# A paired weight load of 512 KB in two buffers, and a normalisation moved to its statistics

## The chip, the cores and the metric

The kernel runs as one program on the 8 NeuronCores of one Trainium2 chip, each core on its own half sequence with its own copy of all weights; the cores exchange nothing. A time is the device time, in microseconds, of the slowest of the eight cores. TensorE is PE in the views, VectorE is DVE, ScalarE is ACT, GpSimd is POOL, and SyncE is SP. DMAs are issued here from two engines: SP issues the weight loads of the feed-forward part, POOL issues everything else.

## What is computed

One pre-norm layer: x = x + attention(layernorm(x)), then x = x + ffn(layernorm(x)). The input is [4, 8192, 1024]; a core has 4096 tokens and a halo of 64 on both sides.

```
# attention: windows of 128 tokens every 64 tokens, 16 heads' width taken as ONE product of 1024
scores = einsum('bwqd,bwkd->bwqk', qw, kw) / sqrt(64);  attn = softmax(scores)
out    = overlap-add of attn @ vw, divided by how many windows cover a token;  out @ Wo + bo
# ffn (weights are ternary, each with a scale per output):
h = silu(tlin(x, w1)) * tlin(x, w2)         # 1024 -> 4096, twice
h = gelu(tlin(h, h1)); h = gelu(tlin(h, h2)) # 4096 -> 4096, twice
return tlin(h, w3)                           # 4096 -> 1024
```

## The kernel before

All instructions are written out in one list by Python; each engine takes its own in that order, and waits on semaphores. Whatever stands behind a waiting instruction on the same engine waits too.

**Setup.** POOL issues the loads of the attention weights (with a cast to bf16 on the way), the first four tiles of x, and then casts the feed-forward weights from float32 in DRAM to bf16 copies in DRAM (emit_conv, line 314): four jobs of 4096 KB (counted in bf16) for w1 and w2, and 18 more for h1, h2 and w3. The latter are issued two at a time at the start of each attention group.

**Attention** works in 17 groups g of 256 tokens (two tiles of 128; attn_group, line 582). A group computes: the output projection of the group before (wo_tile, its first tile ahead of the q and k projections and its second behind them), q and k, the scores and softmax of its windows (window_scores), v and shifted v (v_proj, vs_proj), the products with v (out_tile), and then the transposes of the normalised tiles of group g+1 (ln_transposes). At its end the two tiles of x for group g+2 are loaded (load_x) and their layer norm statistics are taken (ln_stats, line 375): on DVE two bn_stats, one bn_aggr and an addition of epsilon, then Ln and Exp on ACT, which give the reciprocal deviation. The normalisation itself (ln_norm, line 396; DVE, line 398: from a tile of x to lntm, two buffers) is issued one group later, after vs_proj of group g+1, and its result is read by the transposes a little further on. DVE's next work after the statistics is line 546 in wo_tile, which frees PSUM banks that the q projection needs; then DVE waits for POOL's addition (line 553).

**Feed-forward** has eight passes (ffn_pass, line 792): seven of four tiles (512 tokens) and a last one of five (640). A pass keeps its activations in SBUF and streams all weights from the bf16 copies. Its stages are w12 (lines 794 to 851: 32 output blocks oc, for each eight matmuls with w1 at line 810 and eight with w2 at line 824, then Silu on ACT and a product on DVE), h1 and h2 (lines 852 to 896: 32 blocks each of 32 matmuls at line 870), and w3 (line 909). For every oc of w12 SP loads a block of w1 and a block of w2, each [128, 1024] in bf16, 256 KB, into a ring of four buffers w12r (lines 798 and 802); a buffer is free when the eight matmuls that read it have ended. A block of h1, h2 or w3 is [128, 4096], 1024 KB, in a ring of two buffers wbig (line 861). Between w3 and the next pass the next pass's tiles are normalised and transposed (ffn_stage_a), the outputs are transposed back and stored (lines 936 to 955), and POOL reloads four tiles for the pass after (line 757).

Of the kernel before, what the change touches and what calls it, by code (L numbers as in the profile page):

```python
# [9 lines left out]
F32 = mybir.dt.float32  # L10
BF16 = mybir.dt.bfloat16
# [9 lines left out]
NT = TEXT // 128  # L21
NIC = D // 128
DH = 4096
NHC = DH // 128
# [131 lines left out]
def build_nc(trunc=None):  # L156
    nc = bass.Bass("TRN2", target_bir_lowering=False)
# [4 lines left out]
            for k in ("wq", "wk", "wv", "wo")}  # L162
# [6 lines left out]
    sh1_in = nc.dram_tensor("sh1", [128, NHC], F32, kind="ExternalInput").ap()  # L169
    sh2_in = nc.dram_tensor("sh2", [128, NHC], F32, kind="ExternalInput").ap()  # L170
    s3_in = nc.dram_tensor("s3", [128, NIC], F32, kind="ExternalInput").ap()
    w1b = nc.dram_tensor("w1b", [NHC, 128, NIC * 128], F32, kind="ExternalInput").ap()
    w2b = nc.dram_tensor("w2b", [NHC, 128, NIC * 128], F32, kind="ExternalInput").ap()
    h1b = nc.dram_tensor("h1b", [NHC, 128, NHC * 128], F32, kind="ExternalInput").ap()
    h2b = nc.dram_tensor("h2b", [NHC, 128, NHC * 128], F32, kind="ExternalInput").ap()
    w3b = nc.dram_tensor("w3b", [NIC, 128, NHC * 128], F32, kind="ExternalInput").ap()
    out_h = nc.dram_tensor("out", [TOWN, D], F32, kind="ExternalOutput").ap()
    w1s = nc.dram_tensor("w1s", [NHC, 128, NIC * 128], BF16).ap()
    w2s = nc.dram_tensor("w2s", [NHC, 128, NIC * 128], BF16).ap()
    h1s = nc.dram_tensor("h1s", [NHC, 128, NHC * 128], BF16).ap()  # L180
    h2s = nc.dram_tensor("h2s", [NHC, 128, NHC * 128], BF16).ap()
    w3s = nc.dram_tensor("w3s", [NIC, 128, NHC * 128], BF16).ap()
# [2 lines left out]
    ar = Arena(nc, nc.sbuf_bytes_remaining - 1024)  # L185
# [10 lines left out]
    id_f = ar.al("p_idf", [128, 128], F32)  # L196
    mv33 = ar.al("p_mv33", [128, 2 * NT], F32)
    rstd33 = ar.al("p_rstd33", [128, NT], F32)
    w12r = [ar.al(f"p_w12r{i}", [128, NIC * 128], BF16) for i in range(4)]
    wbig = [ar.al(f"p_wbig{i}", [128, NHC * 128], BF16) for i in range(2)]  # L200
    pmark = ar.mark()

# [50 lines left out]
    dv = Ev(ctx.enter_context(nc.semaphore("s_dv")))  # L253
# [4 lines left out]
    sd = DmaPool([Ev(ctx.enter_context(nc.semaphore(f"s_y{i}")))  # L258
                  for i in range(16)])
    E = sched.emit  # L260
# [11 lines left out]
    def cast_w(name, dst):  # L272
# [13 lines left out]
           inc=gd, inc_by=16)  # L286
# [15 lines left out]
    cast_w("wo", wo_s)  # L302

    conv_jobs = []
    for name, src, dst, nb, step in (("w1", w1b, w1s, NHC, 16),
                                     ("w2", w2b, w2s, NHC, 16),
                                     ("h1", h1b, h1s, NHC, 4),
                                     ("h2", h2b, h2s, NHC, 4),
                                     ("w3", w3b, w3s, NIC, 4)):
        for lo in range(0, nb, step):  # L310
            conv_jobs.append((name, src, dst, lo, min(lo + step, nb), step))
    conv_ev = {}
# [5 lines left out]
        conv_ev[(name, lo // step)] = ev  # L318

    for job in list(conv_jobs):  # L320
        if job[0] in ("w1", "w2"):
            emit_conv(job)
            conv_jobs.remove(job)

# [44 lines left out]

    norm_ev = [None] * NT  # L370
    tptile_ev = [None] * NT
    stats_er = [None] * NT
    stats_mv = [None] * NT

    def ln_stats(t):
        sl12 = st12[t % 2]
        mv = mvr[t % 4]
        rst = rstdr[t % 4]
        e1 = E("dv", lambda e, t=t, sl12=sl12: e.bn_stats(
            sl12[:, 0:6], xr[t % 7][:, 0:512]), waits=[xle[t]], inc=dv)  # L380
        e2 = E("dv", lambda e, t=t, sl12=sl12: e.bn_stats(
            sl12[:, 6:12], xr[t % 7][:, 512:1024]), waits=[e1], inc=dv)
        ea = E("dv", lambda e, mv=mv, sl12=sl12: e.bn_aggr(mv[:], sl12[:]),
               waits=[e2], inc=dv)
        ep = E("dv", lambda e, t=t, mv=mv: e.tensor_scalar_add(
            veps[t % 2][:], mv[:, 1:2], EPS), waits=[ea], inc=dv)
        el = E("ac", lambda e, t=t: e.activation(
            lnv[t % 2][:], veps[t % 2][:], AF.Ln, scale=1.0),
            waits=[ep], inc=ac)
        er = E("ac", lambda e, t=t, rst=rst: e.activation(  # L390
            rst[:], lnv[t % 2][:], AF.Exp, bias=0.0, scale=-0.5),
            waits=[el], inc=ac)
        stats_er[t] = er
        stats_mv[t] = (mv, rst)

    def ln_norm(t):
        mv, rst = stats_mv[t]
        norm_ev[t] = E("dv", lambda e, t=t, mv=mv, rst=rst: e.tensor_scalar(
            lntm[t % 2][:], xr[t % 7][:], mv[:, 0:1], rst[:],
            ALU.subtract, ALU.mult),  # L400
            waits=[stats_er[t], tptile_ev[t - 2] if t >= 2 else None], inc=dv)

    def ln_transposes(t, g, lnfm_war):
        last = None
# [177 lines left out]
    def attn_group(g):  # L582
# [102 lines left out]
                v_proj()  # L685
                transpose_upto(j - 1)
        vs_proj()
        if g + 1 <= 16:
            for t in ([2 * (g + 1), 2 * (g + 1) + 1] if g + 1 < 16 else [32]):
                ln_norm(t)  # L690
        lnfm_last_pe[g] = (pe, pe.n)
        transpose_upto(wjs[-1] - 1)
        if OTG[g]:
# [16 lines left out]
    sched.marks = {"setup": len(sched.items)}  # L710
    for t in (0, 1):
        ln_stats(t)
        ln_norm(t)
    evl = None
    for t in (0, 1):
        evl = ln_transposes(t, 0, None)
# [13 lines left out]
        E(en, None, waits=bar)  # L730

    zfree = {0: None, 1: None, 2: None, 3: None}
    w12_free = [None] * 4
    wbig_free = [None] * 2
    wbig_i = [0]
    xmr_free = [None] * 10
# [55 lines left out]
    def ffn_pass(p, tiles):  # L792
# [1 line left out]
        N0 = min(512, TP)  # L794
        stt_ev = None
        for oc in range(NHC):
            sl1, sl2 = (2 * oc) % 4, (2 * oc + 1) % 4
            d1 = E("sy", lambda e, oc=oc, sl=sl1: e.dma_start(
                out=w12r[sl][:], in_=w1s[oc]),
                waits=[conv_ev[("w1", oc // 16)], w12_free[sl1]],  # L800
                inc=sd, inc_by=16)
            d2 = E("sy", lambda e, oc=oc, sl=sl2: e.dma_start(
                out=w12r[sl][:], in_=w2s[oc]),
                waits=[conv_ev[("w2", oc // 16)], w12_free[sl2]],
                inc=sd, inc_by=16)
            z1 = Z[oc % 2]
            z2 = Z[2 + oc % 2]
            mm1 = mm2 = None
            for ic in range(NIC):
                mm1 = E("pe", lambda e, ic=ic, z1=z1, sl=sl1, N0=N0: e.matmul(  # L810
                    z1[:, 0:N0], w12r[sl][:, ic * 128:ic * 128 + 128],
                    flnfm[:, ic * TPMAX:ic * TPMAX + N0],
                    start=(ic == 0), stop=(ic == NIC - 1)),
                    waits=([d1, zfree[oc % 2]] if ic == 0 else []) +
                          ([flnfm_ev_c[ic]] if oc < 2 else []),
                    inc=(pe if (ic == NIC - 1 and TP <= 512) else None))
                if TP > 512:
                    mm1 = E("pe", lambda e, ic=ic, z1=z1, sl=sl1, TP=TP: e.matmul(
                        z1[:, 512:TP], w12r[sl][:, ic * 128:ic * 128 + 128],
                        flnfm[:, ic * TPMAX + 512:ic * TPMAX + TP],  # L820
                        start=(ic == 0), stop=(ic == NIC - 1)),
                        inc=(pe if ic == NIC - 1 else None))
            for ic in range(NIC):
                mm2 = E("pe", lambda e, ic=ic, z2=z2, sl=sl2, N0=N0: e.matmul(  # L824
                    z2[:, 0:N0], w12r[sl][:, ic * 128:ic * 128 + 128],
                    flnfm[:, ic * TPMAX:ic * TPMAX + N0],
                    start=(ic == 0), stop=(ic == NIC - 1)),
                    waits=([d2, zfree[2 + oc % 2]] if ic == 0 else []) +
                          ([flnfm_ev_c[ic]] if oc < 2 else []),
                    inc=(pe if (ic == NIC - 1 and TP <= 512) else None))  # L830
                if TP > 512:
                    mm2 = E("pe", lambda e, ic=ic, z2=z2, sl=sl2, TP=TP: e.matmul(
                        z2[:, 512:TP], w12r[sl][:, ic * 128:ic * 128 + 128],
                        flnfm[:, ic * TPMAX + 512:ic * TPMAX + TP],
                        start=(ic == 0), stop=(ic == NIC - 1)),
                        inc=(pe if ic == NIC - 1 else None))
            w12_free[sl1] = mm1
            w12_free[sl2] = mm2
            su = E("ac", lambda e, oc=oc, z1=z1, TP=TP: e.activation(  # L839
                usb[oc % 2][:, 0:TP], z1[:, 0:TP], AF.Silu,  # L840
                scale=s1_s[:, oc:oc + 1]),
                waits=[mm1, usb_free[oc % 2]], inc=ac)
            zfree[oc % 2] = su
            st = E("dv", lambda e, oc=oc, z2=z2, TP=TP: e.scalar_tensor_tensor(  # L844
                aT[:, oc * TPMAX:oc * TPMAX + TP], z2[:, 0:TP],
                s2_s[:, oc:oc + 1], usb[oc % 2][:, 0:TP], ALU.mult, ALU.mult),
                waits=[mm2, su, aT_last_pe[0] if oc == 0 else None], inc=dv)
            zfree[2 + oc % 2] = st
            usb_free[oc % 2] = st
            aT_ev_c[oc] = st  # L850
            stt_ev = st
# [151 lines left out]
def _host_inputs(L0_attn_x, L0_attn_Wq, L0_attn_bq, L0_attn_Wk, L0_attn_bk,  # L1003
# [14 lines left out]
    def blocked(wT, nb):  # L1018
        K = wT.shape[0]
        r = wT.reshape(K // 128, 128, nb, 128)  # L1020
        return np.ascontiguousarray(r.transpose(2, 1, 0, 3).reshape(nb, 128, K))
# [15 lines left out]
        "s1": colvec(L0_ffn_w1_s, NHC), "s2": colvec(L0_ffn_w2_s, NHC),  # L1037
        "sh1": colvec(L0_ffn_h1_s, NHC), "sh2": colvec(L0_ffn_h2_s, NHC),
        "s3": colvec(L0_ffn_w3_s, NIC),
        "w1b": blocked(w1T, NHC), "w2b": blocked(w2T, NHC),  # L1040
        "h1b": blocked(h1T, NHC), "h2b": blocked(h2T, NHC),
        "w3b": blocked(w3T, NIC),
    }
# [38 lines left out]
```

How the kernel before makes its waits and increments, by code:

```python
    def run(self, name, eng):  # L120
        names = name if isinstance(name, (set, frozenset)) else {name}
        for en, fn, waits, inc in self.items:
            if en not in names:
                continue
            for h, v in waits:
                eng.wait_ge(h, v)
            inst = fn(eng) if fn is not None else None
            if inc is not None:
                h, n = inc
                inst.then_inc(h, n)
```

## Time and profile before

| what | us |
|---|---|
| median of 3 runs | 6718.24 |
| the runs | 6702.84, 7757.34, 6718.24 |
| the profiled execution | 6702.84 |
| its span on the slowest core (core 4) | 6701.2 |
| span of the other cores | 6685.8 to 6698.7 |
| TensorE busy (share of the span) | 5942.4 (89%) |
| first matmul of the feed-forward part | at 1457.6 |

The eight cores differ by 0.2%, with granted clocks of 0.944 to 0.946. The run of 7757.34 us was a disturbed one. The page cuts the span into 40 slices of 167.5 us: TensorE is busy 1 to 5 tenths of a slice for the first six, then rises, and from 1.5 ms on it is busy nine tenths or more. So there are two kernels in one, with different limits: attention to about 1440 us, and the feed-forward part of about 5250 us. A row with "[x us <-Y]" says how long the engine was idle before the instruction and what released it; in the chain of waits each piece of time stands with what it was spent on.

### The profile page before, as it was taken

Reading aid. Unit: us, or ns where it says so; the run is one execution under the profiler, and the core shown is the slowest. Engines: PE = TensorE matmul, PEld = TensorE weight load, DVE = VectorE, ACT = ScalarE, POOL = GpSimd, SP = SyncE. Lnnn points to the kernel's source line nnn. Section 1 sums busy time; section 2 is a strip of 40 time slices with the busy share of each in tenths; the row PEclk is TensorE's granted clock in tenths of the full one; section 3 lists DMA queues with packets and bytes.
Section 4 is the critical chain, followed back from the end, with each engine's and each line's share of the span. In section 5 each row is a group of like instructions: output and inputs, shape, how many; then the busy total and the mean of one; then the engine's idle time right before and its main releaser. Section 6 shows DMA issues by size and latency. Waiting matters only on the chain.

```text
span 6701.2 us, 81934 instructions; the slowest of 8 cores (6685.8 to 6701.2 us)
## 1 busy us (share of the span) xinstructions
PE 5942.4 (89%) x31241; PEld 2935.6 (44%) x31241; DVE 957.2 (14%) x2389; ACT 648.2 (10%) x1080; POOL 169.3 (3%) x207
## 2 busy tenths in 40 slices
PE   2155558779999999999999999999999999999998
PEld 1133335434444444444444444444444444455555
DVE  1144446530002000200010011001000200020000
ACT  0000000011001110110010101000100110011000
POOL 0000001110000000000000000000000000000000
PEclk7577779989999999999999999999999999999999
DMA  9999970124444444444354444444444444433333
GB/s 140 117 126 127 127 109 29 36 83 154 151 152 150 155 151 151 157 151 151 145 164 151 152 152 154 153 151 150 155 155 151 154 152 153 154 119 123 125 121 109
DMA packets 180211, 914.02 MB, mean 136 GB/s; under 512 B 20144, under 2 KB 20208, under 8 KB 102784
## 3 DMA queue, kind: packets, MB, share of 16 engines
q1 hardware_dynamic: 156672, 738.27, 31.8%
q0 software_dynamic: 23168, 170.52, 16.2%
q8 instruction: 268, 4.39, 0.3%
q14 instruction: 103, 0.84, 0.1%
HBM read 975.29 MB, written 126.35 MB: 164 GB/s over the span
## 4 chain that ended last, share of the span: by engine, by line
PE 82%; another core or an unknown queue 6%; DVE 5%; DMA 4%; issue 2%; POOL 1%; ACT 0%; DVEq 0%; POOLq 0%; SPq 0%; ACTq 0%
PE Z L870 53%; PE Z L909 6%; PE Z L824 6%; PE Z L810 6%; PE Z L602 3%; PE Z L879 2%; PE Z L665 1%; DMA a_x<-x_ext 1%; PE Z L637 1%; POOL a_xm L553 1%; PE Z L538 1%; PE Z L777 1%; DVE f_lnfm L781 0%; DMA p_wbig<-h1s 0%
## 5 line engine op out<-in xcount | busy, mean ns | idle before, releaser
L870 PE MATMUL Z<-f_aT,p_wbig 128*128 128x512 bf16 x8192 | 1826.9, 379 | 7.8 <-DMA p_wbig<-h1s 6.1
L870 PE MATMUL Z<-f_bT,p_wbig 128*128 128x512 bf16 x8192 | 1827.2, 379 | 2.6 <-ACT f_aT L890 1.8
L870 PEld LDWEIGHTS Z<-f_aT,p_wbig 128*128 128x128 bf16 x8192 | 801.3, 98 | 976.0 <-issue 12.2
L870 PEld LDWEIGHTS Z<-f_bT,p_wbig 128*128 128x128 bf16 x8192 | 801.2, 98 | 970.2 <-issue 4.8
L924 DVE TENSOR_SCALAR f_o3T<-Z,p_s 128x512 f32<-128x512 f32 (+1 forms) x64 | 49.1, 768 | 4070.8 <-PE Z L909 3452.0
L602 PE MATMUL Z<-a_lnfm,a_wq 128*128 128x256 bf16 (+1 forms) x1088 | 169.1, 329 | 472.8 <-DVE a_wot L546 418.7
L824 PE MATMUL Z<-f_lnfm,p_w12r 128*128 128x512 bf16 x2048 | 501.5, 382 | 20.1 <-DMA p_w12r<-w2s 15.7
L810 PE MATMUL Z<-f_lnfm,p_w12r 128*128 128x512 bf16 x2048 | 500.7, 382 | 7.0 <-DMA p_w12r<-w1s 6.5
L909 PE MATMUL Z<-f_aT,p_wbig 128*128 128x512 bf16 x2048 | 457.9, 379 | 0.8 <-DMA p_wbig<-w3s 0.8
L602 PEld LDWEIGHTS Z<-a_lnfm,a_wq 128*128 128x128 bf16 x1088 | 124.6, 119 | 518.1 <-issue 482.0
L890 ACT ACTIVATE f_aT<-Z,p_sh 128x512 bf16<-128x512 f32 (+1 forms) x256 | 179.3, 701 | 1649.2 <-PE Z L870 1396.4
L890 ACT ACTIVATE f_bT<-Z,p_sh 128x512 bf16<-128x512 f32 (+1 forms) x256 | 179.3, 700 | 1586.4 <-PE Z L870 1342.7
L824 PEld LDWEIGHTS Z<-f_lnfm,p_w12r 128*128 128x128 bf16 x2048 | 200.6, 98 | 269.6 <-issue 36.0
L810 PEld LDWEIGHTS Z<-f_lnfm,p_w12r 128*128 128x128 bf16 x2048 | 200.8, 98 | 252.4 <-issue 16.9
L909 PEld LDWEIGHTS Z<-f_aT,p_wbig 128*128 128x128 bf16 x2048 | 200.2, 98 | 243.0 <-issue 2.3
L844 DVE SCALAR_TENSOR_TENSOR f_aT<-Z,p_s,f_u 128x512 bf16<-128x512 f32 (+1 forms) x256 | 196.5, 767 | 734.0 <-PE Z L824 619.7
L839 ACT ACTIVATE f_u<-Z,p_s 128x512 f32<-128x512 f32 (+1 forms) x256 | 179.3, 701 | 739.4 <-PE Z L810 629.8
L879 PE MATMUL Z<-f_aT,p_wbig 128*128 128x128 bf16 x1024 | 224.3, 219 | 0.0
L879 PE MATMUL Z<-f_bT,p_wbig 128*128 128x128 bf16 x1024 | 224.3, 219 | 0.0
L637 PE MATMUL Z<-a_wv,a_lnfm 128*128 128x512 bf16 x528 | 143.5, 435 | 44.4 <-ACT a_pr L442 44.4
L955 POOL DMA_DIRECT2D out<-f_ost x31 | 16.6, 537 | 4563.2 <-DVE f_ost L942 4563.2
L777 PE MATMUL Z<-p_idf,f_lntm 128*128 128x128 f32 x264 | 68.2, 403 | 69.3 <-DVE f_lntm L768 66.6
(93 smaller groups left out, 2499.0 us busy)
## 6 DMA issues: line engine op xcount, KB each, us to landing
p_wbig<-h1s SPq DMA_DIRECT2D x256, 1024.0 KB, 4.8
p_wbig<-h2s SPq DMA_DIRECT2D x256, 1024.0 KB, 4.8
p_w12r<-w1s SPq DMA_DIRECT2D x256, 256.0 KB, 2.7
p_w12r<-w2s SPq DMA_DIRECT2D x256, 256.0 KB, 2.7
p_wbig<-w3s SPq DMA_DIRECT2D x64, 1024.0 KB, 4.8
h1s<-h1b POOLq DMA_DIRECT2D x8, 4096.0 KB, 198.5
h2s<-h2b POOLq DMA_DIRECT2D x8, 4096.0 KB, 111.0
a_x<-x_ext POOLq DMA_DIRECT2D x33, 512.0 KB, 47.7
```

Source lines behind the costliest of these rows:

```text
L538: mmlast = E("pe", lambda e, ic=ic, oh=oh, zt=zt, zo=zo, u=u: e.matmul(zt[:, zo:zo + 512], outsb[u % 4][:, ic * 128:ic * 128 + 128], wo_s[ ...
L602: w=wsb, g=g, TT=TT: e.matmul(zt[:, zo:zo + TT], w[:, ic * D + oc * 128:ic * D + oc * 128 + 128], lnfm[g % 2][:, ic * GTE:ic * GTE + TT], ...
L637: zo=zo, g=g: e.matmul(zt[:, zo:zo + 512], lnfm[g % 2][:, ic * GTE + it * 128:ic * GTE + it * 128 + 128], wv_s[:, ic * D + oh * 512:ic * D ...
L777: tp = E("pe", lambda e, c=c, sl=sl, k=k: e.transpose(sl, flntm[k % 2][:, 128 * c:128 * c + 128], id_f[:]), waits=[en, zfree[zi] if (k == ...
L810: mm1 = E("pe", lambda e, ic=ic, z1=z1, sl=sl1, N0=N0: e.matmul(z1[:, 0:N0], w12r[sl][:, ic * 128:ic * 128 + 128], flnfm[:, ic * TPMAX:ic ...
L824: mm2 = E("pe", lambda e, ic=ic, z2=z2, sl=sl2, N0=N0: e.matmul(z2[:, 0:N0], w12r[sl][:, ic * 128:ic * 128 + 128], flnfm[:, ic * TPMAX:ic ...
L839: su = E("ac", lambda e, oc=oc, z1=z1, TP=TP: e.activation(usb[oc % 2][:, 0:TP], z1[:, 0:TP], AF.Silu, scale=s1_s[:, oc:oc + 1]), waits=[m ...
L844: st = E("dv", lambda e, oc=oc, z2=z2, TP=TP: e.scalar_tensor_tensor(aT[:, oc * TPMAX:oc * TPMAX + TP], z2[:, 0:TP], s2_s[:, oc:oc + 1], u ...
L870: N0=N0: e.matmul(zb[:, 0:N0], wbig[ws][:, ic * 128:ic * 128 + 128], src[:, ic * TPMAX:ic * TPMAX + N0], start=(ic == 0), stop=(ic == NHC ...
L879: src=src, TP=TP: e.matmul(zb[:, 512:TP], wbig[ws][:, ic * 128:ic * 128 + 128], src[:, ic * TPMAX + 512:ic * TPMAX + TP], start=(ic == 0), ...
L890: TP=TP: e.activation(dst[:, pc * TPMAX:pc * TPMAX + TP], zb[:, 0:TP], AF.Gelu, scale=scl[:, pc:pc + 1]),
L909: mml = E("pe", lambda e, hc=hc, zb=zb, ws=wslot, N0=N0: e.matmul(zb[:, 0:N0], wbig[ws][:, hc * 128:hc * 128 + 128], cT[:, hc * TPMAX:hc * ...
```

## The change

1. w1 and w2 are put side by side by the host: the input is w12b, [32, 128, 2048], and its bf16 copy in DRAM is w12s. The four cast jobs cover 8 blocks each, not 16, and have the same bytes as before.
2. The ring w12r has two buffers of [128, 2048] bf16 (512 KB each over 128 partitions), not four of [128, 1024]. The ring's bytes are the same. Per oc SP issues one load, which waits for w12_free of its buffer, and that is now the end of the w2 matmuls of oc-2 for the whole buffer. The w1 matmuls and the w2 matmuls both wait for this one load.
3. ln_norm is no function of its own any more: its instruction stands at the end of ln_stats, directly after Ln and Exp of the same tile, on which it waits.

```
-    w12r = [ar.al(f"p_w12r{i}", [128, NIC * 128], BF16) for i in range(4)]
+    w12r = [ar.al(f"p_w12r{i}", [128, 2 * NIC * 128], BF16) for i in range(2)]
...
-    for name, src, dst, nb, step in (("w1", w1b, w1s, NHC, 16),
-                                     ("w2", w2b, w2s, NHC, 16),
+    for name, src, dst, nb, step in (("w12", w12b, w12s, NHC, 8),
...
-        stats_er[t] = er
-        stats_mv[t] = (mv, rst)
-
-    def ln_norm(t):
-        mv, rst = stats_mv[t]
         norm_ev[t] = E("dv", lambda e, t=t, mv=mv, rst=rst: e.tensor_scalar(
             lntm[t % 2][:], xr[t % 7][:], mv[:, 0:1], rst[:],
             ALU.subtract, ALU.mult),
-            waits=[stats_er[t], tptile_ev[t - 2] if t >= 2 else None], inc=dv)
+            waits=[er, tptile_ev[t - 2] if t >= 2 else None], inc=dv)
...
         vs_proj()
-        if g + 1 <= 16:
-            for t in ([2 * (g + 1), 2 * (g + 1) + 1] if g + 1 < 16 else [32]):
-                ln_norm(t)
...
-            sl1, sl2 = (2 * oc) % 4, (2 * oc + 1) % 4
+            sl1 = oc % 2
+            sl2 = sl1
             d1 = E("sy", lambda e, oc=oc, sl=sl1: e.dma_start(
-                out=w12r[sl][:], in_=w1s[oc]),
-                waits=[conv_ev[("w1", oc // 16)], w12_free[sl1]],
+                out=w12r[sl][:], in_=w12s[oc]),
+                waits=[conv_ev[("w12", oc // 8)], w12_free[sl1]],
                 inc=sd, inc_by=16)
-            d2 = E("sy", lambda e, oc=oc, sl=sl2: e.dma_start(
-                out=w12r[sl][:], in_=w2s[oc]),
-                waits=[conv_ev[("w2", oc // 16)], w12_free[sl2]],
-                inc=sd, inc_by=16)
+            d2 = d1
...
-                    z2[:, 0:N0], w12r[sl][:, ic * 128:ic * 128 + 128],
+                    z2[:, 0:N0],
+                    w12r[sl][:, 1024 + ic * 128:1024 + ic * 128 + 128],
...
-            w12_free[sl1] = mm1
-            w12_free[sl2] = mm2
+            w12_free[sl1] = mm2
```

## Rows read from the trace of the kernel before

**Rows 1.** The page's chain of waits, shares of the span by line

```profile
PE Z L870 53%; PE Z L909 6%; PE Z L824 6%; PE Z L810 6%; PE Z L602 3%; PE Z L879 2%; PE Z L665 1%; DMA a_x<-x_ext 1%; PE Z L637 1%; POOL a_xm L553 1%; PE Z L538 1%; PE Z L777 1%; DVE f_lnfm L781 0%; DMA p_wbig<-h1s 0%
```

**Rows 2.** Busy time by stretch: attention (three), w12, h1 and h2, w12 of last pass

```profile
core 4: us, PE busy (x) PEld busy (x) DVE busy (x) ACT busy (x) POOL busy (x), PEclk, DMA share, GB/s
170.00:340.00 170.00, 29.25 (x193) 19.43 (x194) 23.14 (x67) 3.05 (x14) 5.08 (x6) 0.56 1.00 117
510.00:680.00 170.00, 100.60 (x661) 61.15 (x659) 72.21 (x217) 11.31 (x38) 15.99 (x16) 0.80 1.00 127
1204.00:1264.00 60.00, 48.08 (x325) 29.59 (x323) 35.41 (x106) 5.37 (x18) 6.90 (x6) 0.91 0.11 36
1470.00:1560.00 90.00, 90.00 (x419) 40.78 (x418) 19.52 (x26) 17.87 (x26) 0.00 (x0) 1.00 0.53 153
2220.00:2600.00 380.00, 378.83 (x1755) 171.44 (x1754) 0.00 (x0) 37.79 (x55) 0.00 (x0) 1.00 0.42 152
5930.00:6030.00 100.00, 100.00 (x738) 56.60 (x737) 20.33 (x23) 18.27 (x23) 0.00 (x0) 1.00 0.42 122
```

**Rows 3.** Waits of PE in the feed-forward part: total us, times, longest

```profile
PE Z L824 <- DMA p_w12r<-w2s: 15.7, 7, 3.9
PE Z L810 <- DMA p_w12r<-w1s: 6.5, 3, 3.4
PE Z L870 <- DMA p_wbig<-h1s: 6.1, 6, 2.4
```

**Rows 4.** Timeline of DVE at the end of a group, inside the cast phase

```profile
718.29 0.69 DVE L379 BATCH_NORM_STATS2 a_st<-a_x 128x6 f32<-128x512 f32 x1 [25.34 <-DMA a_x<-x_ext]
```

**Rows 5.** Timeline of PE, then of SP, in the first pass's w12

```profile
1500.99 1.89 PE L810 MATMUL Z<-f_lnfm,p_w12r 128*128 128x512 bf16 x8
1502.72 1.89 PE L824 MATMUL Z<-f_lnfm,p_w12r 128*128 128x512 bf16 x8
...
1503.01 0.32 SPq L798 DMA_DIRECT2D p_w12r<-w1s  x1
```

**Rows 6.** DMA: SP's queue, landings of w12r (1464 to 1556) and wbig (1600 to 1960), stores

```profile
q1 hardware_dynamic: 156672, 738.27, 31.8%
...
DMA to landing us min/median/max: 2.3/2.7/3.6
...
DMA to landing us min/median/max: 4.6/4.8/7.5
...
out<-f_ost POOLq DMA_DIRECT2D x31, 512.0 KB, 3.4
```

**Rows 7.** Start of the second pass: POOL's reloads, then the chain of waits

```profile
2097.39 2.33 POOL L757 DMA_DIRECT2D f_xm<-xms  x4 [2.08 <-issue]
...
2098.23 8.52 DMA p_w12r<-w2s
2107.00 3.42 PE Z L824 x8
```

**Rows 8.** Chain of waits where h1 of the second pass begins

```profile
2200.86 6.68 DMA p_wbig<-h1s
```

**Rows 9.** Timeline of DVE in a group behind the cast phase, group 11

```profile
1135.58 1.53 DVE L398 TENSOR_SCALAR a_lntm<-a_x,a_mv,a_rstd 128x1024 f32<-128x1024 f32 x2
1137.02 0.48 DVE L467 CAST a_aT<-Z 128x128 bf16<-128x128 f32 x2
...
1145.53 0.15 DVE L385 TENSOR_SCALAR a_veps<-a_mv 128x1 f32<-128x1 f32 x1
1145.63 0.69 DVE L379 BATCH_NORM_STATS2 a_st<-a_x 128x6 f32<-128x512 f32 x1
```

**Rows 10.** Timeline of DVE in the setup, tile 1: normalised directly after its statistics

```profile
31.97 0.15 DVE L385 TENSOR_SCALAR a_veps<-a_mv 128x1 f32<-128x1 f32 x1
32.82 0.81 DVE L398 TENSOR_SCALAR a_lntm<-a_x,a_mv,a_rstd 128x1024 f32<-128x1024 f32 x1 [0.70 <-ACT a_rstd L390]
33.55 0.88 DVE L414 CAST a_lnfm<-Z 128x128 bf16<-128x128 f32 x4
```

More of the change, by code:

```diff
@@ L171, in build_nc @@
     s3_in = nc.dram_tensor("s3", [128, NIC], F32, kind="ExternalInput").ap()
-    w1b = nc.dram_tensor("w1b", [NHC, 128, NIC * 128], F32, kind="ExternalInput").ap()
-    w2b = nc.dram_tensor("w2b", [NHC, 128, NIC * 128], F32, kind="ExternalInput").ap()
+    w12b = nc.dram_tensor("w12b", [NHC, 128, 2 * NIC * 128], F32,
+                          kind="ExternalInput").ap()
     h1b = nc.dram_tensor("h1b", [NHC, 128, NHC * 128], F32, kind="ExternalInput").ap()
@@ L177, in build_nc @@
     out_h = nc.dram_tensor("out", [TOWN, D], F32, kind="ExternalOutput").ap()
-    w1s = nc.dram_tensor("w1s", [NHC, 128, NIC * 128], BF16).ap()
-    w2s = nc.dram_tensor("w2s", [NHC, 128, NIC * 128], BF16).ap()
+    w12s = nc.dram_tensor("w12s", [NHC, 128, 2 * NIC * 128], BF16).ap()
     h1s = nc.dram_tensor("h1s", [NHC, 128, NHC * 128], BF16).ap()
@@ L320, in build_nc @@
     for job in list(conv_jobs):
-        if job[0] in ("w1", "w2"):
+        if job[0] == "w12":
             emit_conv(job)
@@ L371, in build_nc @@
     tptile_ev = [None] * NT
-    stats_er = [None] * NT
-    stats_mv = [None] * NT
     def ln_stats(t):
@@ L712, in build_nc @@
         ln_stats(t)
-        ln_norm(t)
     evl = None
@@ L732, in build_nc @@
     zfree = {0: None, 1: None, 2: None, 3: None}
-    w12_free = [None] * 4
+    w12_free = [None] * 2
     wbig_free = [None] * 2
@@ L832, in ffn_pass @@
                     mm2 = E("pe", lambda e, ic=ic, z2=z2, sl=sl2, TP=TP: e.matmul(
-                        z2[:, 512:TP], w12r[sl][:, ic * 128:ic * 128 + 128],
+                        z2[:, 512:TP],
+                        w12r[sl][:, 1024 + ic * 128:1024 + ic * 128 + 128],
                         flnfm[:, ic * TPMAX + 512:ic * TPMAX + TP],
@@ L1039, in _host_inputs @@
         "s3": colvec(L0_ffn_w3_s, NIC),
-        "w1b": blocked(w1T, NHC), "w2b": blocked(w2T, NHC),
+        "w12b": np.ascontiguousarray(np.concatenate(
+            [blocked(w1T, NHC), blocked(w2T, NHC)], axis=2)),
         "h1b": blocked(h1T, NHC), "h2b": blocked(h2T, NHC),
```

## The prediction

> **What bounds the kernel now.** I read the page's chain of waits first. It is matmuls nearly throughout, above all line 870 (h1 and h2), which the change does not touch; lines 810 and 824, which it does, have 6% each [rows 1]. Then the table of busy time by stretch [rows 2], where three regimes are to be seen. In attention up to about 970 us, the cast phase, the DMA engines are busy all the time (share 1.00) while PE is busy 101 of 170 us. Behind it the DMA share is 0.11, a group takes about 60 us, and no one engine is full (PE 48 us, DVE 35 us of 60): the chain passes from DVE to POOL to PE. In the feed-forward part PE is busy without a gap at full clock (1.00, its 2.4 GHz level), and the DMA share is 0.53 in w12 and 0.42 in h1 and h2. Third, PE's waits: in the whole feed-forward part it waits only 15.7 + 6.5 us for w12 blocks and 6.1 us for the first h1 blocks [rows 3]. So nothing waits much for what is being altered; the question is which cover the change uses up.
>
> **The cast jobs.** The bytes are the same, the order is the same, and source and destination of a job are contiguous before and after. I cost this at nothing. Both bounds are near it: the w1 and w2 jobs (rows of 2 KB) and the h1 jobs (rows of 8 KB) go through the same saturated engines, at 117 GB/s (170 to 340 us) and at 127 (510 to 680 us, where x and the spills, which are copied without a cast, are mixed in) [rows 2]. A row length of 4 KB lies between them.
>
> **The normalisation, in the cast phase.** There the end of a group is a wait for x behind cast jobs in POOL's DMA queue: DVE was idle 25.34 us before its first statistics [rows 4]. The moved instructions lengthen DVE's work after this landing by some 3 us, and shorten it before by half of that; the next x is waited for all the same, because the DMA engines set the period. What hides it is this wait. Cost 0; without that cover it would be 1.5 us per group for nine groups, 14 us.
>
> **The normalisation, behind the cast phase.** Before, the statistics of two tiles follow each other at once: from the addition of epsilon to the next instruction DVE takes 0.10 us (1145.53 to 1145.63), and the two normalisations stand later, ahead of the casts of the attention weights (a_aT), and hold these for 1.44 us (1135.58 to 1137.02) [rows 9]. After, DVE must wait for Ln and Exp in place. The setup shows exactly this order: 31.97 (epsilon) to 33.55 (next instruction) is 1.58 us, with 0.70 us idle in it [rows 10]. Extra per tile: 1.58 - 0.10 = 1.48 us, per group 2.96 us. Behind it on DVE stands line 546, which frees banks for the q projection, then POOL's addition and the q evictions, on which PE already waits in every group: no slack. The saving of 1.44 us is real too, since PE waits for a_aT at that place. Net 1.52 us per full group. The landings of x for groups 10 to 15 (six ends of groups) and one tile of group 16 (half a cost) lie behind the cast phase: costs 6 x 2.96 + 1.48 = 19.2 us, savings in groups 9 to 14 and half in 15, 6 x 1.44 + 0.72 = 9.4 us. Net **+10 us**, from 0 (if the wait were hidden) to 19 (if only the cost were on the path).
>
> **The w12 loads, steady.** A group of eight matmuls takes 1.727 us (1500.99 to 1502.72), so an oc takes C = 3.454 us. The load that reuses a buffer is issued 0.29 us after the next group has begun (1503.01 against 1502.72) [rows 5], and from a landing to the matmuls 0.25 us pass (2098.23 + 8.52 to 2107.00) [rows 7]. Before, a w1 buffer is freed three groups before its next use: 5.18 - 0.29 - 0.25 = 4.64 us of room for a load of 2.7 us. After, the 512 KB buffer is freed two groups ahead: 3.454 - 0.54 = **2.91 us of room**. So what does a load of 512 KB take? The row is not there for SP, and I build it from its neighbours, 2.7 us for 256 KB and 4.8 us for 1024 KB [rows 6]. The packets of SP's queue fit one packet per partition row: 512 x 128 + 576 x 128, plus 16 for each of 1088 DMAs, is 156672 [rows 6]. Over 16 engines that is 8 rows each. Engine time for eight rows of 2 KB: 0.53 x 1.727 = 0.92 us; for eight of 8 KB: 0.43 x 6.91 = 2.97 us (share between 0.42 and 0.44) [rows 2]. Per row 114 ns and 371 ns, hence 29 ns + 43 ns per KB, and 200 ns for 4 KB, 1.60 us for eight. What is left of the two landings, 2.7 - 0.92 and 4.8 - 2.97, is a fixed 1.8 us. Together **3.4 us** for 512 KB. Bounds from rows: 3.3 with the efficiency of 8 KB rows, 3.6 with that of 2 KB rows; wider, 3.0 from the 512 KB stores (3.4 us at the median, 2.9 at the least) and 4.8 from the 1024 KB load. I take 3.4, since both nearest rows, of the same queue and direction, agree on it.
>
> 3.4 is over 2.91. With two buffers the period of two oc is the chain matmuls, issue, load, start: 3.454 + 0.29 + 3.4 + 0.25 = 7.39 us against 6.91. PE stops 0.48 us in every second oc. The passes of 512 tokens have 26 steady oc each (15 pairs in the first pass, where no reload disturbs), so 6 x 13 + 15 = 93 pairs, and 93 x 0.48 = **+45 us**; with 3.3 it is 35, with 3.6 it is 63. In the last pass an oc is a quarter longer (the traffic falls from 153 to 122 GB/s [rows 2]), 4.3 us, and the load is hidden: 0.
>
> A rule that speaks against the merge stands in the Trainium skill, Perfetto Trace Analysis, section DMA Optimizations: splitting a DMA into smaller pieces can let some work start sooner where the DMA engines are mostly idle. The same section also says the opposite for rows of 2 KB, that going to 4 or 8 KB can raise throughput much; by that one the DMA share of 0.53 would fall to 0.46, which gains nothing where PE sets the pace. And DMA: Bandwidth & Descriptors, section Anatomy of one DMA, gives 2.0 us plus bytes over 436 GB/s: an estimate of 3.2 us for this load and +26 us in the place of +45.
>
> **The start of a pass.** POOL's four reloads of 512 KB come just when w12 loads need the engines: a w2 block took 8.52 us, PE stood 3.6 us and its next eight matmuls took 3.42 us, at the lower clock level (1.2 GHz) [rows 7]. After, the loads are fewer, later and have 4 KB rows like the reloads. If the queues share by packets, a 512 KB load takes 1.8 + 2 x 1.6 = 5.0 us there, and the stops for oc 2 to 5 add up to about 3.2 us (1.6 + 0.5 + 0.55 + 0.5) where they were 22.2 / 6 = 3.7 us a pass. I take **0**, from -20 (no stop is left) to +20.
>
> **The start of h1.** The first h1 block is queued behind the last w12 load, which is now 256 KB longer: 0.7 us later, of 6.68 us [rows 8]; the late oc 31 gives half of this back. **+2 us** over seven passes. SP's issues fall by 256 of 0.32 us, and SP idles: 0.
>
> **The sum.** 10 + 45 + 0 + 2 = 57 us, on the profiled execution's 6702.84 us: **6760 us**. The median shown lies 15 us above that execution; I stay with the execution. The change should make it 0.9% slower.
>
> **Rivals.**
> 1. *The load is hidden* (20 in 100). If 512 KB land in 2.9 us, as the fastest stores do, no oc stops, and +10 to +15 us are left: 6715. Against it: both SP sizes put it at 3.3 or more.
> 2. *Slower by over 2%* (8 in 100). A load near the 4.8 us of 1 MB, by contention of the cores in step, makes the pair 8.79 us, 1.88 us more: 93 x 1.88 + 12 = +187 us, 6890. It takes a load of over 4.2 us to pass 2%. For it: single landings of 3.6 and 7.5 us [rows 6], and the lower clock after a long stop [rows 7]. Against: medians near the least values.
> 3. *Faster, by the longer rows* (9 in 100). If 4 KB rows end the stops beside the reloads (-22 us, and some 10 us of low clock) and the load is hidden, with +10 from attention: 6681. It decides only if both hold.
>
> The likeliest case, 63 in 100, has its own range 6735 to 6790. The range of 8 in 10 takes in most of the first rival and the longer loads: 6705 to 6815. What a measurement can tell here is about 2%, 134 us; so faster 1 in 100, slower 8, within 91.
>
> **What the profile should show.** The landing of w12 near 3.4 us; PE waits for it at line 810 alone, 0.4 to 0.5 us in every second oc, some 45 us in all beyond the pass starts, none in the last pass; groups behind the cast phase 1.5 us longer, with DVE waiting 0.7 us for ACT per tile; the end of the cast phase where it was, near 970 us. A landing under 3.0 or over 4, or a cast phase that ends elsewhere, would make the prediction wrong.

## The result, and the profile after

| | before | after |
|---|---|---|
| profiled execution | 6702.84 us | 6801.46 us |
| span of its slowest core | 6701.2 us | 6799.8 us |
| spans of its cores | 6685.8 to 6701.2 | 6783.1 to 6799.8 |
| ratio of the runs, after to before | | 1.0149 (1.0133 to 1.0164) |

The change makes the kernel 1.5% slower, 99 us; 57 us were forecast. Many runs of every kernel had one die at a lower clock; all ratios leave them out.

The chain of waits on the page after shows the new item at once. Before, no load of w12 stood among the lines of the chain [rows 1]:

```profile
PE Z L856 51%; PE Z L895 6%; DMA p_w12r<-w12s 5%; PE Z L795 5%; PE Z L809 5%; DMA a_x<-x_ext 4%; PE Z L593 3%; PE Z L865 2%; POOL a_xm L544 1%; PE Z L656 1%; PE Z L529 1%; PE Z L628 1%; PE Z L764 1%; DVE a_wot L537 0%
```

The lines have moved by some numbers: L795 and L809 are the w1 and w2 matmuls (L810 and L824 before), L856 is h1 and h2. PE's waits in the feed-forward part (total us, times, longest) answer [rows 3], where they were 22.2 us for w12 and 6.1 us for h1:

```profile
PE Z L795 <- DMA p_w12r<-w12s: 88.8, 97, 5.2
...
PE Z L856 <- DMA p_wbig<-h1s: 1.1, 2, 0.7
```

The page's rows on SP's queue and on the w12 loads, which answer [rows 6]: 119808 packets are 256 x 128 + 576 x 128 + 16 x 832, so a row is still one packet, now of 4 KB.

```profile
q1 hardware_dynamic: 119808, 738.25, 30.8%
...
p_w12r<-w12s SPq DMA_DIRECT2D x256, 512.0 KB, 3.5
```

And the stretches that answer [rows 2]; the columns are those given there, here for core 0:

```profile
170.00:340.00 170.00, 27.19 (x183) 18.58 (x186) 23.74 (x65) 2.59 (x12) 5.05 (x6) 0.56 1.00 115
510.00:680.00 170.00, 102.91 (x670) 62.51 (x675) 72.41 (x218) 11.65 (x40) 15.95 (x16) 0.79 1.00 126
1208.00:1270.00 62.00, 49.71 (x321) 30.42 (x325) 35.95 (x108) 5.37 (x18) 6.89 (x6) 0.86 0.10 35
1492.00:1582.00 90.00, 84.32 (x367) 35.62 (x373) 17.27 (x23) 15.80 (x23) 0.00 (x0) 0.98 0.43 140
2230.00:2610.00 380.00, 376.55 (x1718) 171.28 (x1753) 1.50 (x2) 39.07 (x56) 0.00 (x0) 1.00 0.42 152
6010.00:6140.00 130.00, 125.65 (x906) 70.69 (x924) 25.63 (x29) 23.01 (x29) 0.00 (x0) 1.00 0.36 122
```

The cast phase is as it was, so is h1. A group behind the cast phase is longer and has a lower clock (0.86 for 0.91), and in w12 PE is busy 84 of 90 us where it was busy all of them.

Where the 99 us are. The first matmul of w12 starts at 1456 us before and at 1470 us after (medians of the eight cores): **+14 us**. The w12 stages of the seven passes of 512 tokens, from the first w1 matmul to the first of h1, add up to 820.4 us before and 907.1 us after: **+87 us**. Of these, the blocks from the seventh to the last (25 periods a pass) took 604.1 us and take 677.3 us, **+73 us**, and the first six blocks with the step to h1 take **+14 us**. The w12 stage of the last pass takes 144.2 us for 139.8, **+4 us**, 3.4 us of it six waits for w12 loads, the longest 1.2 us. The stages between change by -3 us in all. (The stage sums are from PE's timeline of the slowest core of each profiled execution, where attention's share is 10 and not 14 us: 10 + 87 + 4 - 3 = 98 of the 99. This core is at the upper end: the medians of the eight cores are +81 us for the seven stages and +66 us for their late blocks.)

### The profile page after: what moved, and what is told of

Read it like the earlier page. It is cut to its first block, busy times and chain, and to the rows that moved or that the text cites. A ratio compares the mean times of both kernels' runs of the same rounds, so it can differ in the third digit from the quotient of the medians.

```text
span 6799.8 us, 80335 instructions; the slowest of 8 cores (6783.1 to 6799.8 us)
## 1 busy us (share of the span) xinstructions
PE 5941.5 (87%) x30664; PEld 2928.4 (43%) x31241; DVE 957.1 (14%) x2389; ACT 647.9 (10%) x1080; POOL 169.2 (2%) x207
## 3 DMA queue, kind: packets, MB, share of 16 engines
q1 hardware_dynamic: 119808, 738.25, 30.8%
## 4 chain that ended last, share of the span: by engine, by line
PE 77%; DMA 10%; another core or an unknown queue 4%; DVE 4%; issue 3%; POOL 1%; ACT 0%; DVEq 0%; POOLq 0%; SPq 0%; ACTq 0%
PE Z L856 51%; PE Z L895 6%; DMA p_w12r<-w12s 5%; PE Z L795 5%; PE Z L809 5%; DMA a_x<-x_ext 4%; PE Z L593 3%; PE Z L865 2%; POOL a_xm L544 1%; PE Z L656 1%; PE Z L529 1%; PE Z L628 1%; PE Z L764 1%; DVE a_wot L537 0%
## 5 line engine op out<-in xcount | busy, mean ns | idle before, releaser
L856 PE MATMUL Z<-f_aT,p_wbig 128*128 128x512 bf16 x8011 | 1812.8, 379 | 9.5 <-DVE f_aT L830 1.1
L856 PE MATMUL Z<-f_bT,p_wbig 128*128 128x512 bf16 x8004 | 1812.8, 379 | 8.5 <-DMA p_wbig<-h2s 0.7
L856 PEld LDWEIGHTS Z<-f_aT,p_wbig 128*128 128x128 bf16 x8192 | 801.1, 98 | 969.7 <-issue 4.1
L856 PEld LDWEIGHTS Z<-f_bT,p_wbig 128*128 128x128 bf16 x8192 | 801.0, 98 | 968.6 <-issue 3.1
L795 PE MATMUL Z<-f_lnfm,p_w12r 128*128 128x512 bf16 x1988 | 499.2, 385 | 97.5 <-DMA p_w12r<-w12s 88.8
L809 PE MATMUL Z<-f_lnfm,p_w12r 128*128 128x512 bf16 x2010 | 496.1, 382 | 7.4 <-DVE f_ost L928 5.9
L795 PEld LDWEIGHTS Z<-f_lnfm,p_w12r 128*128 128x128 bf16 x2048 | 191.2, 98 | 375.3 <-issue 180.4
L809 PEld LDWEIGHTS Z<-f_lnfm,p_w12r 128*128 128x128 bf16 x2048 | 201.8, 99 | 254.1 <-issue 18.7
L529 PE MATMUL Z<-a_wo,a_out 128*128 128x512 bf16 x496 | 124.8, 409 | 6.2 <-DVE a_lnfm L405 4.0
```

Source lines behind the costliest of these rows:

```text
L529: mmlast = E("pe", lambda e, ic=ic, oh=oh, zt=zt, zo=zo, u=u: e.matmul(zt[:, zo:zo + 512], outsb[u % 4][:, ic * 128:ic * 128 + 128], wo_s[ ...
L856: N0=N0: e.matmul(zb[:, 0:N0], wbig[ws][:, ic * 128:ic * 128 + 128], src[:, ic * TPMAX:ic * TPMAX + N0], start=(ic == 0), stop=(ic == NHC ...
```

## Experiments

Each ratio is to the kernel before on the same chip; stage times of the kernel before are those of its profiled execution above. "Late part" is the sum of the 25 late periods over the seven passes, 604.1 us when nothing stops.

### The ring alone

The kernel before with parts 1 and 2 of the change; ln_norm stays where it was.

```
-    w12r = [... [128, NIC * 128] ... for i in range(4)]
+    w12r = [... [128, 2 * NIC * 128] ... for i in range(2)]
```

> The kernel before with the paired weight load in two buffers of 512 KB, and the normalisation left where it was. My theory: the ring costs the rest of the loss, about +88 us, ratio 1.013; attention ends where it ended before. Rival: the two parts act together (the clock or the DMA queues), then this and the normalisation alone do not add up to the whole, 1.0149.

Measured: 1.0145 (1.0116 to 1.0174). The feed-forward part begins at 1458 us (median of the cores; 1456 before). So the ring is most of the loss, nothing is lost before its time, and 1.0145 with the 14 us of the next experiment comes to the whole within the intervals: no sign that the parts act on each other. In the profiled executions the median core takes 6781 us here, 6694 us before and 6793 us in the changed kernel: 87 of 99 us.

### The normalisation alone, twice

```
         er = E("ac", ... AF.Exp ...)
+        norm_ev[t] = E("dv", ... tensor_scalar ..., waits=[er, tptile_ev[t - 2] ...])
...
-        if g + 1 <= 16:
-            for t in (...): ln_norm(t)
```

> The kernel before with the third part of the change alone: the normalisation stands directly behind its statistics; the weight ring is the old one (four buffers of 256 KB). My theory: the extra 2.96 us per group at the end of a group and the saving of 1.44 us ahead of the transposes give +10 us, all of it between 970 and 1440 us, so a ratio of 1.0015; the cast phase is unchanged. Rival: the saving is not on the path, then +19 us (1.003). Rival: the wait in DVE is hidden, then 0.

This run gave no ratio. Cores 0 to 3 of its profiled execution, at a granted clock of 0.941, took 6700.9 to 6715.8 us, where cores of the kernel before take 6679 to 6703. So it ran again:

> The normalisation directly behind its own statistics, the old ring, once more beside the kernel before, since the first time hardly a run was free of disturbance. My theory: +14 us, ratio 1.002, as the undisturbed cores of the first time showed (6698 to 6716 us against 6679 to 6703).

Measured: 1.0029 (1.0013 to 1.0045), or 19 us, from 9 to 30. From the statistics of the group that ends the cast phase to those of the sixth group behind it, the cores need 368.3 us at the median (366.5 to 369.5); in the kernel before 354.3 us, in the changed kernel 367.5 us. (The kernel before was profiled on another chip.) That is +2.3 us a group. My +1.5 was short.

What became longer is seen in DVE's timeline of the changed kernel, group 11:

```profile
1148.42 0.15 DVE L381 TENSOR_SCALAR a_veps<-a_mv 128x1 f32<-128x1 f32 x1
1149.34 0.81 DVE L389 TENSOR_SCALAR a_lntm<-a_x,a_mv,a_rstd 128x1024 f32<-128x1024 f32 x1 [0.77 <-ACT a_rstd L386]
1150.07 0.69 DVE L375 BATCH_NORM_STATS2 a_st<-a_x 128x6 f32<-128x512 f32 x1
```

1.65 us from the addition of epsilon to the next instruction, where it was 0.10 [rows 9]; 1.58 were forecast from the setup [rows 10]. The saving is there too: the a_aT casts now follow the last a_vs directly. Two tiles cost 3.1 us, less 1.44 us: 1.66 us. The rest of the 2.3 us is PE, which is slower after its stop:

```profile
1160.77 6.30 PE L593 MATMUL Z<-a_lnfm,a_wq 128*128 128x256 bf16 x32 [4.30 <-DVE a_qT L609]
```

The same 32 q matmuls took 5.05 us in group 11 of the kernel before. PE had also stood 1.58 us for a_wot just before. Over the six groups on all eight cores, the stretch from the first statistics to a_wot takes 7.15 us for 4.16 (+3.0, 2.96 forecast), and 30 of these q matmuls take 6.40 us for 5.85 (+0.55). The granted clock from 1030 to 1330 us is 0.89 after and 0.94 before. The Trainium skill, TensorE: Matmul & The Clock Gate, section HAM oscillation, says that waits between bursts of matmuls can bring the low clock level back each time; these two numbers agree.

### The same moved work without the waits

Both tiles' statistics first, then both normalisations:

```
             for t in (...): ln_stats(t)
+            for t in (...): ln_norm(t)
```

> The kernel before with its old ring; at the end of a group the statistics of both tiles are taken first, and then both are normalised. The first normalisation finds its reciprocal deviation long ready, the second finds it ready behind the first. My theory: of the 3.1 us that the changed kernel adds at the end of a group, 1.6 us are DVE's waits for ACT, and these go; 1.5 us of moved work stay there, against 1.44 us saved ahead of the transposes: 0 to +5 us, the feed-forward part begins at 1456 to 1461 us where it began at 1456 (median of the cores) in the kernel before and at 1470 in the changed one. Rival: it is the longer stop of PE and its lower clock after it that costs, whatever DVE does in it, then half of the +14 us stays.

Measured: 1.0012 (0.9999 to 1.0026); the same six groups take 355.6 us at the median, +1.3 us where the interleaved order has +14 (13 us apart on one chip). (The start of the feed-forward part can't be used as I had put it: on this chip the cast phase itself ended later, at about 978 us, also in the repeat above.) DVE's timeline, group 11:

```profile
1161.29 0.15 DVE L385 TENSOR_SCALAR a_veps<-a_mv 128x1 f32<-128x1 f32 x1
1161.47 1.56 DVE L398 TENSOR_SCALAR a_lntm<-a_x,a_mv,a_rstd 128x1024 f32<-128x1024 f32 x2
1162.94 1.28 DVE L546 SCALAR_TENSOR_TENSOR a_wot<-Z,p_bob 128x512 f32<-128x512 f32 x2
```

No idle time is left between the three. So moving 1.5 us of DVE work costs nothing, since as much is freed elsewhere; what costs is that a two-step chain over ACT stands in DVE's queue once per tile. The rival, by which half of the loss would stay, fell. A lower mean clock alone costs little here: it is 0.90 in this run from 1030 to 1330 us, nearly as low as in the changed kernel, but the q matmuls on which DVE's next work waits take 5.90 us for 5.85. What is lost is the time of the slow matmuls that stand in the chain.

### Late release with small loads

The old ring of four 256 KB buffers, but both of a block's buffers count as free only at the end of its w2 matmuls:

```
-            w12_free[sl1] = mm1
+            w12_free[sl1] = mm2
```

> The kernel before, with four buffers and two loads of 256 KB per block as before, but both buffers count as free only when the w2 matmuls of their block have ended, as in the changed kernel. My theory: what costs is the longer landing of 512 KB against a room of 2.91 us; w1 of 256 KB (2.7 us) just fits, and w2, which follows it by 0.3 to 0.9 us, has 1.7 us more. So 0 to +15 us, ratio 1.000 to 1.002. Rival: what costs is the late release as such, that a load is always late once it waits for the block before the last; then nearly the whole +88 us, 1.013.

Measured: 1.0072 (1.0045 to 1.0100). I had given it 1.002 at most. The w12 stages take 855.3 us, +35: late part 625.8 us (+22), beginnings of passes +13. (The rest of its +48 us is not the ring's: the profiled core came to w12 at 1471.8 us, where the median core of the same execution did at 1458.) PE waits at the w1 matmuls:

```profile
PE Z L810 <- DMA p_w12r<-w1s: 50.0, 35, 5.5
```

w1 should "just fit": 2.7 us in a room of 2.91. It does at the median (2.60 us) and at the mean (2.78 us) of the late blocks, but 32 of 175 landings take longer than 2.91 us, up to 4.8 us. The kernel before has nearly the same landings of w1 (mean 2.73 us, 23 of 175 over 2.91, the longest 4.4 us), and its room of 4.64 us hides them all. So 35 of the ring's 87 us are had without any larger load, and the +13 us at the start of the passes are nearly all of the +14 us there.

### The size of the load

The changed kernel with 384 KB per paired load (the last quarter of the columns is left from an earlier load and multiplied as it is, so the product with this half of w2 comes from old weights):

```
-                out=w12r[sl][:], in_=w12s[oc]),
+                out=w12r[sl][:, 0:wd], in_=w12s[oc, :, 0:wd]),    # wd = 1536
```

> The changed kernel, but each paired load brings only 1536 of the 2048 columns (384 KB), except the first two of the first pass; the last quarter of the columns, half of w2, stays from an earlier load and is multiplied as before. My theory: the landing sets the period of two blocks. Mean landings are 2.7 us for 256 KB and 3.6 us for 512 KB, so about 3.2 us here, a period of 7.2 in place of 6.91 us, 0.13 us per block where the changed kernel loses 0.42: about +22 us in the steady part, and with the normalisation (+14) and some 8 at the pass starts a ratio near 1.0065. Rival: the late release costs the same whatever the size, then 1.012 to 1.015.

Measured: 1.0103 (1.0080 to 1.0126), between the two theories. The landing of single loads is 3.19 us at the mean of the late parts (2.8 to 5.3 us), and the late part takes 645.0 us (+41, where I had +22). With the neighbours, each on its profiled core and over the late parts of all seven passes:

| kernel | load | mean landing | late part | if every load took the mean |
|---|---|---|---|---|
| before | 256 KB, released early | 2.74 us | 604.1 us | 0 |
| late release | 2 x 256 KB | 2.78 us (w1) | +22 us | 0 |
| 384 KB | 384 KB | 3.19 us | +41 us | +24 us |
| changed | 512 KB | 3.57 us | +73 us | +58 us |

The last column goes by the chain of the prediction, 3.99 us and the landing for two blocks. The loss rises with the landing, but in every late-released ring it is 15 to 22 us more than the mean landing explains. The reason is given with the steady stops, in the part on the prediction.

### A third buffer

```
+    w12r.append(ar.al("f_w12r2", [128, 2 * NIC * 128], BF16))   # in memory free in the ffn part
-            sl1 = oc % 2
+            sl1 = w12_i[0] % 3
```

> The changed kernel with a third buffer of 512 KB, which lies in memory that attention uses for other things and is first loaded when attention has ended. My theory: the room for a load grows from 2.91 to 6.37 us, over the 3.6 us of a landing, so the stops in the steady part (73 us) go, and a part of those at the start of a pass (13 us); what stays is the normalisation, so a ratio of 0.998 to 1.003. Rival: 512 KB loads slow the queue itself by contention, then it stays over 1.008.

This run gave no ratio. In its profiled execution cores 2 to 5, at granted clocks of 0.939 to 0.942, took 6680.2 to 6691.3 us, where the kernel before takes 6679 to 6703: no loss is left, though the slower order of the normalisation is in it. The other four, at 0.932 to 0.937, took up to 6748.8 us. The late part is that of the kernel before on all eight cores, so no steady stop is left on any. The landing on core 3 did not get shorter (min, median, max from 1492 to 1565 us; below it the changed kernel, 1492 to 1585 us):

```profile
DMA to landing us min/median/max: 3.6/3.6/3.8
```

```profile
DMA to landing us min/median/max: 3.1/3.3/5.2
```

It is the room that grew, not the load that got faster; 512 KB loads as such do no harm.

### The reloads, out of the start of a pass

In the kernel before and in the changed one, POOL's reloads of the next tiles are issued one at a time during h1:

```
-        if p + 2 < len(FFN_PASSES):
-            for t in FFN_PASSES[p + 2][:2]: emit_reload(t)
...
+                if stage == "h1" and p + 1 < len(FFN_PASSES) and \
+                        pc % 5 == 4 and pc // 5 < len(FFN_PASSES[p + 1]):
+                    emit_reload(FFN_PASSES[p + 1][pc // 5], mml)
```

> The kernel before, with the reloads of the next pass's tiles taken from the start of a pass and issued one at a time during h1 (behind its blocks 4, 9, 14, 19, 24). My theory: the stops at the start of passes 2 to 7 come from these reloads; those passes' w12 stages take 115.7 to 119.0 us against 112.9 in the first, so about -30 us, ratio 0.9955, and the large h1 loads bear a single reload beside them (4.8 us of a room of 6.4). Rival: the stops come from the output stores, which stay; then no change.

Measured: 0.9951 (0.9922 to 0.9980). All of the first seven w12 stages take 111.1 to 112.4 us, and the waits for w12 loads are gone from PE's list; h1 is left with

```profile
PE Z L870 <- DMA p_wbig<-h1s: 3.7, 4, 2.5
```

So the stops at the start of a pass came from the reloads, not from the stores, which stayed.

> The changed kernel with the same move of the reloads. My theory: its first six blocks of passes 2 to 7 fall from 30 us to the 23 us of its steady part, -40 to -50 us in all, and the steady part stays at 3.88 us per block; ratio 1.008. Rival: steady stops come from traffic of POOL's queue left over from the start, then the steady part shortens too and the ratio comes to 1.003.

Measured: 1.0108 (1.0065 to 1.0152). The w12 stages shrink from 907.1 to 877.8 us, all of it in the first blocks, and the late part stays (680.4 for 677.3 us). The steady stops don't come from POOL's queue. The 29 us are under the 40 I had, since the first six blocks only fall to the changed kernel's own slow pace, with stops of their own.

### A kernel that beats both

Three paired buffers, the normalisation in its old place, the reloads in h1:

> Paired loads of 512 KB in three buffers, the normalisation left in its old place (issued behind vs_proj), and the reloads moved into h1. My theory: nothing of the two losses is left, and the stops beside the reloads go too: as the kernel before less 30 us, 0.9955 or a little below, no w12 stage over 113 us. Rival: the depth of the ring in w12 adds nothing over moving the reloads, then it equals that kernel.

Measured: 0.9924 (0.9883 to 0.9964); its four runs are 6661.1 to 6663.5 us, four of the five of the kernel before on that chip 6696.0 to 6703.4 us, and the fifth 6738.7; without this one the ratio is 0.9945. Moving the reloads in the old ring gave 6667.3 and 6668.7 us: the deeper ring adds some 6 us at most. Its w12 stages take 111.0 to 112.2 us, and PE waits for no w12 load. In w12 the DMA engines are busy 0.44 of the time for nearly the bytes that took 0.53 before [rows 2]:

```profile
1470.00:1560.00 90.00, 90.00 (x419) 40.79 (x417) 19.52 (x26) 18.13 (x27) 0.00 (x0) 1.00 0.44 149
```

The Trainium skill, Perfetto Trace Analysis, section DMA Optimizations, says that putting small transfers together, from 2 KB to 4 or 8 KB, can raise throughput much; here, with rows of 4 KB for 2 KB, the engine time per byte fell by 15%, and the time of the kernel by next to nothing.

## The prediction, step by step

**Right: what is not touched.** The cast phase ended at 964.4 to 967.1 us before and at 961.5 to 968.0 us after, with a DMA share of 1.00 and 115 to 126 GB/s: the moved work was hidden there, and the longer rows of the cast jobs changed nothing. In the last pass, where I had 0, the load is hidden but for 3.4 us.

**Right mechanism, too small: the normalisation, +14 for +10 us.** The terms on DVE were right to 5% (1.55 for 1.48 us a tile, 1.44 us saved). What was left out is that PE's matmuls after the longer stop are slower, 0.6 us a group. "No slack" was right in that every microsecond of DVE there came out at the end.

**Right mechanism, too small: the steady stops, +73 for +45 us.** This is the term that failed. The chain is as it was forecast, matmuls, issue, load, start. The chain of waits of the changed kernel, in the first pass:

```profile
1489.16 1.74 PE Z L809 x8
...
1490.97 4.52 DMA p_w12r<-w12s
1495.50 0.24 issue
1495.74 1.89 PE Z L795 x8
```

The load is issued 0.08 us after the matmuls that free its buffer have ended (they began at 1489.00 in PE's timeline and took 1.89 us), and the 0.24 us from landing to start are there. What differs is the 4.52. The mean landing in the late parts was 3.50, 3.39, 3.46, 3.63, 3.81, 3.73 and 3.48 us in the seven passes, 3.57 over all, and the median of all 3.42; my 3.4, built from medians, was right as a median. That gives 3.99 + 3.57 = 7.56 us for two blocks, 0.33 us a block, and over 175 blocks 58 us. The other 15 us come from the spread. A block starts when its own load has landed and when the block before it has ended, whichever is later. So a late load of one buffer also delays the other, and an early one gives nothing back. The rule can be tried on the traces: put the measured landings of the late blocks through it, one by one, and add up the stops. On the profiled core of the changed kernel that gives 70 us, and 73 were measured; on all eight cores 62 to 73 us for 63 to 73 measured. For the 384 KB loads it gives 40 of 41 us, for the late release 20 of 22 us. My step "PE stops 0.48 us in every second oc" took the two buffers for independent, and a median for a mean; the two errors have the same sign. The late-release run shows the spread alone: a load that fits at the median and at the mean still cost 22 us there.

**Wrong: the start of a pass, +14 for 0 + 2 us.** The stops come earlier and are longer: in the second pass after, oc 2 waits, for 3.54 us, where before it was the w2 half of oc 3 that waited first:

```profile
2120.36 1.89 PE L795 MATMUL Z<-f_lnfm,p_w12r 128*128 128x512 bf16 x8 [3.54 <-DMA p_w12r<-w12s]
...
2124.75 1.89 PE L795 MATMUL Z<-f_lnfm,p_w12r 128*128 128x512 bf16 x7 [0.77 <-DMA p_w12r<-w12s]
...
2129.69 1.89 PE L795 MATMUL Z<-f_lnfm,p_w12r 128*128 128x512 bf16 x8 [1.33 <-DMA p_w12r<-w12s]
```

5.64 us of stops, where I had 3.2. The load of oc 2 took 6.62 us and not 5.0: issued at 2113.50 it met the output stores and the four reloads (2115.81), and I had counted the reloads alone, and from oc 3 on. The size of the load is not what the +14 us hang on: the late release with loads of 256 KB has +13 us there. The step to h1 went the other way, 1.1 us of waits for 6.1 [rows 3]; I had +2. In the first pass h1's first load was issued 7.22 us ahead of h1 where it was 6.60, and did not land later for it (6.01 us for 6.25).

**The rivals.** That the load is hidden fell: 3.1 us was the shortest landing seen, over the room of 2.91. The 512 KB stores, whose 2.9 us had spoken for it, are no model of a load of the same size. Slower by over 2% fell as well; the mean landing stayed under the 4.2 us that it needed. The rule that splitting lets work start sooner (the Trainium skill, Perfetto Trace Analysis, section DMA Optimizations) pointed the right way for this ring; by that rule, the trace agrees, with 1.0145 for the merge alone. The fit that the prediction set beside its own, 2.0 us plus bytes over 436 GB/s (the Trainium skill, DMA: Bandwidth & Descriptors, section Anatomy of one DMA), gave an estimate of 3.2 us, near the shortest landing here (3.1) and under the mean of 3.57. The page gives it for DMAs that GpSimd issues; these are issued by SP, which the prediction did not say.

**The range** held: 6705 to 6815 us, with the runs at 6801 to 6812. The likeliest case's own range, 6735 to 6790, did not.

What stays open is why the landings spread, and why they were longer in the fifth and sixth pass (3.81 and 3.73 us). All eight cores come to w12 within 9 us of each other and each streams its own copy of the weights; whether they disturb each other was not tried, since all of them run one program.

## What to carry to other kernels

Count a ring in the time between the release of a buffer and its next use, not in bytes: merging two loads into one buffer of twice the size kept the bytes and cut this room from 4.64 to 2.91 us; releasing the old buffers as late cost 35 of the 87 us by itself. Compare the room with the slow landings, not with the median: with two buffers in turn every late load is paid in full and no early one is paid back. And before a chain over another engine is put into a queue in which others wait, look whether two such chains can be laid side by side; the same work cost 14 us in the one order and 1 us in the other.

## What the runs showed of the hardware

- Landings of loads of one size differ by pass and by run. 512 KB landed in 3.3 us at the median in the first pass of the changed kernel, and in 3.6 us in the three-buffer ring. On the profiled core of the kernel that beats both the median of a pass is 3.25 us in the first and 3.98 us in the second. In the first of these passes a load has mostly landed before the next is issued, 3.45 us later, and in the second it never has; which of the two is the cause is not shown. PE waits for no load in either. The 1024 KB loads of h1, which none of the kernels altered, had medians of 4.8 to 5.2 us in the different runs.
- Rows of 4 KB cost 0.44 x 3.454 = 1.52 us of engine time per 512 KB, where eight rows of 2 KB for each of two loads cost 1.83 us. The 1.60 us built from the two neighbours was 5% off.
- On one of the chips on which these kernels ran the cast phase ended at 975 to 982 us, on the others at 962 to 969 us, with the same order of the normalisation too.
